# Cross attention on one Trainium2 core: row-tiled scores from unmasked queries, and softmax key sums by matmuls with ones

**Trace summary.** How to read it: one execution, slowest core, us unless ns; L and a number is a source line. 1 busy time by engine, 2 the same in 40 slices (tenths; PEclk the granted TensorE clock), 3 DMA queues, 4 the chain that set the end, 5 groups by cost and what they waited for, 6 DMA issues and landing times.

```text
span 367.0 us, 5524 instructions
## 1 busy us (share of the span) xinstructions
PE 279.9 (76%) x1541; PEld 199.9 (54%) x1541; DVE 204.9 (56%) x546; ACT 125.8 (34%) x347; POOL 113.8 (31%) x148
## 2 busy tenths in 40 slices
PE   0106569999999999997287799996788799999600
PEld 0004346676777777775165577774545466666300
DVE  2999758922334333333299977756578434433414
ACT  2552653113121211211065587765532133322000
POOL 3000610061154444323433133200100437674332
PEclk9999999999999999999589899999999999999955
DMA  6999980030021211201510000000200113231163
GB/s 223 434 421 423 423 316 2 0 89 14 0 73 59 71 57 59 74 30 46 184 61 1 0 3 2 0 0 3 100 16 0 52 52 99 88 97 63 62 222 135
DMA packets 10847, 37.19 MB, mean 101 GB/s; under 512 B 2880, under 2 KB 3904, under 8 KB 9536
## 3 DMA queue, kind: packets, MB, share of 16 engines
q1 hardware_dynamic: 5616, 24.70, 17.1%
q0 software_dynamic: 4224, 12.06, 10.4%
q10 hardware_dynamic: 976, 0.02, 0.1%
HBM read 28.66 MB, written 8.13 MB: 100 GB/s over the span
## 4 chain that ended last, share of the span: by engine, by line
PE 41%; DVE 23%; issue 14%; POOL 9%; DMA 6%; ACT 4%; SPq 1%; POOLq 0%; DVEq 0%; ACTq 0%
PE bank L751 16%; PE bank L770 9%; POOL yd L396 5%; PE bank L856 5%; PE bank L870 3%; PE bank L759 2%; DVE rows L987 2%; POOL rows L388 2%; DMA tmp<-yd 2%; DMA x<-in_x 2%; DVE quant L930 2%; PE bank L884 2%; DVE tmp L930 2%; DVE x L1352 2%; DVE st L934 2%
## 5 line engine op out<-in xcount | busy, mean ns | idle before, releaser
L751 PE MATMUL bank<-W,tmp 128*128 x232 | 79.6, 479 | 0.0
L770 PE MATMUL bank<-W,tmp 128*128 (+1 forms) x272 | 67.4, 380 | 0.0
L396 POOL DMA_INDIRECT yd<-tmp,goes_to x38 | 37.5, 987 | 73.5 <-DVE tmp L1303 73.5
L1296 DVE COPY tmp<-bank 128x384 f32<-128x384 f32 (+1 forms) x38 | 18.8, 494 | 70.2 <-PE bank L759 70.1
L751 PEld LDWEIGHTS bank<-W,tmp 128*128 128x128 f32 x232 | 41.2, 190 | 18.8 <-issue 6.9
L770 PEld LDWEIGHTS bank<-W,tmp 128*128 128x128 f32 x272 | 47.6, 190 | 4.4
L388 POOL DMA_INDIRECT rows<-xn,comes_from x38 | 36.7, 965 | 38.0 <-DVE comes_from L1270 22.3
L555 ACT ACTIVATE tmp<-bank 128x341 f32<-128x341 f32 (+1 forms) x36 | 15.6, 434 | 67.6 <-PE bank L751 67.6
L856 PE MATMUL bank<-ctx_n,W 128*128 (+1 forms) x128 | 34.4, 396 | 2.6 <-ACT W L632 1.8
L601 ACT ACTIVATE tmp<-bank,negmax 128x256 f32<-128x256 f32 x64 | 29.8, 472 | 18.0 <-DVE negmax L1375 18.0
L751 PE MATMUL bank<-W,xT 128*128 128x341 f32 (+1 forms) x96 | 32.7, 479 | 0.0
(11 more groups left out here) (171 smaller groups left out, 365.2 us busy)
## 6 DMA issues: line engine op xcount, KB each, us to landing
W<-in_w SPq DMA_DIRECT2D x4, 2132.0 KB, 21.9
W<-in_w SPq DMA_DIRECT2D x4, 1408.0 KB, 38.5
tmp<-yd SPq DMA_DIRECT2D x16, 256.0 KB, 4.8
xn<-rows POOLq DMA_DIRECT2D x4, 512.0 KB, 4.2
W<-in_w SPq DMA_DIRECT2D x1, 1066.0 KB, 10.5
ctx_t<-in_ctx_t SPq DMA_DIRECT2D x2, 512.0 KB, 6.3
x<-in_x SPq DMA_DIRECT2D x2, 512.0 KB, 8.1
ctx_n<-in_ctx_n SPq DMA_DIRECT2D x1, 1024.0 KB, 30.5
```

The source lines that it names most:

```text
L396: g.indirect_dma_start(out=l.yd, out_offset=bass.IndirectOffsetOnAxis(ap=goes_to[:, j:j + 1], axis=0), in_=yrow[t % 2], in_offset=None).th ...
L751: last = mm(ps[bank][:, 0:n], tokens, cols(w, k * l.per_kb + at, n), start=(k == 0), stop=(k == KB - 1))
L770: last = mm(bank, hT[t % 2][:, c, :], cols(w, l.down + c * D, D), start=(c == 0), stop=(c == C - 1))
L1296: v.tensor_copy(hT[t % 2][:, 0:l.chunks, :].rearrange("p c t -> p (c t)"), ps[5][:, 0:l.chunks * P]).then_inc(l.hT_by_dve, 1)
```

**Timings so far.**

- time, median of 3 runs: 372.83 us (371.63 to 373.27)
- profiled execution, its own time: 368.8 us
- span of the profiled execution: 367.0 us
- busy over the span: TensorE 279.9 us, VectorE 204.9, ScalarE 125.8, GpSimd 113.8
- 188 to 212 us (first part of the attention): VectorE busy 22.9 of 24.0 us, TensorE 19.3
- 212 to 248 us (its steady part): TensorE busy 35.6 of 36.0 us, VectorE 25.7
- TensorE's granted clock (full speed is 1.00): 1.00 from 188 to 200 us, 0.78 from 200 to 206, 0.94 from 206 to 212, then 1.00 to 266
- VectorE's multiply of values and weight (L1398): 3.8 us for 8, 476 ns each
- VectorE's add of it to x: 3.5 us for 4 and 2.5 us for 4
- VectorE's statistics of a tile (L934), from 190 to 300 us: 4.5 us for 12, 418 ns each
- ScalarE's exponentials (L601): 29.8 us for 64, and 12.8 us for 64 reads of the accumulator
- GpSimd's masking of queries (L447): 11.4 us for 6

**Computes.**

```python
def _L1_xattn_ref(q, k, v):            # q = layernorm(x); k = v = ctx_2048, all (4, 256, 256)
    N_HEADS = 8
    bs, width, T = q.shape
    S = k.shape[-1]
    ch = width // N_HEADS
    qh = q.reshape(bs * N_HEADS, ch, T)
    kh = k.reshape(bs * N_HEADS, ch, S)
    vh = v.reshape(bs * N_HEADS, ch, S)
    scale = 1.0 / math.sqrt(ch)
    attn = jnp.einsum('bct,bcs->bts', qh * scale, kh * scale)
    attn = jax.nn.softmax(attn, axis=-1)
    out = jnp.einsum('bts,bcs->bct', attn, vh)
    return out.reshape(bs, width, T)

x = x + jnp.tanh(g_xattn[0]) * _L0_xattn_ref(_layernorm(x, axis=-1), ctx_2048)
x = x + jnp.tanh(g_ffn[0]) * _L0_ffn_ref(_layernorm(x, axis=-1), ...)       # mixture of experts
x = x + jnp.tanh(g_xattn[1]) * _L1_xattn_ref(_layernorm(x, axis=-1), ctx_2048, ctx_2048)
x = x + jnp.tanh(g_ffn[1]) * _L1_ffn_ref(_layernorm(x, axis=-1), ...)       # mixture of experts
```

**Change tried.** The queries are no longer masked or staged. A head's score matmul reads only its own 32 rows of the normalised tile and of the keys, and the matmuls of two heads, which lie in different rows of the array and write different banks, alternate. The unit of the pipeline becomes two heads (16 units instead of 32): one maximum over four score blocks of 256, with one maximum for each head and query as before, four exponentials without an accumulated sum, one copy each by ScalarE and VectorE. The sums over the keys come from TensorE: matmuls of 32 columns of ones with the turned probabilities, which leave each head's sums on its 32 rows beside the values. VectorE inverts them there (128 x 256), multiplies, and GpSimd adds the result to x. Values are read straight from the transposed context. The matmuls that spread the inverses, ScalarE's copies of them, and the hardware loops of two iterations are gone. In the diff "..." stands for what is left out, removed function bodies for the most part.

```diff
--- before.py
+++ after.py
@@ -160,25 +160,18 @@
-        probs = [tmp[:, i * NT * D:(i + 1) * NT * D].rearrange("p (h t s) -> p h t s", h=QUADS, t=2)
-                 for i in range(2)]
+        probs = [tmp[:, i * QUADS * S:(i + 1) * QUADS * S].rearrange("p (h s) -> p h s", h=QUADS) for i in range(2)]
         probsT = [v.rearrange("p (h k t) -> p h k t", h=QUADS, k=2)
                   for v in (xT[:, :, :].rearrange("p k t -> p (k t)"), quant[:, :].bitcast(F32))]
-        qs = [W0[:, i * QUADS * S:(i + 1) * QUADS * S].rearrange("p (h t) -> p h t", h=QUADS) for i in range(2)]
-        q_first = [rows[1][:, i * D:(i + 1) * D] for i in range(2)]
         keys = ctx_n[:, :, :, :].rearrange("p b k s -> p (b k s)")
-        vs = [rows[1][:, (4 + i) * D:(5 + i) * D].rearrange("p (k w) -> p k w", k=2) for i in range(2)]
-        weight = rows[1][:, 6 * D:7 * D]
-        attn = rows[1][:, 7 * D:8 * D]
+        inverse_sum, attn = ([rows[1][:, (4 + 2 * n + i) * D:(5 + 2 * n + i) * D] for i in range(2)] for n in range(2))
-        of_head = sb("of_head", [P, QUADS])
@@ -206,10 +199,10 @@
-        negmax = [sb(f"negmax{i}", [P, QUADS, 2]) for i in range(2)]
...
+        negmax = [sb(f"negmax{i}", [P, QUADS]) for i in range(2)]
+        score = ctx.enter_context(nc.psum_tensor("score", [P, QUADS, 512], F32))
+        ps = [score[:, i, :] for i in range(QUADS)]
+        ps += [ctx.enter_context(nc.psum_tensor(f"bank{i}", [P, 512], F32)) for i in range(QUADS, 8)]
@@ -230,12 +223,10 @@
-        q_first_ready = sem("q_first_ready")
...
+        q_normed, s_psum, negmax_ready, exp_done, pT_psum, pT_by_dve, pT_by_act = (
+            sem(n) for n in ("q_normed", "s_psum", "negmax_ready", "exp_done", "pT_psum", "pT_by_dve", "pT_by_act"))
+        pv_psum, inverted, attn_ready, attn_added = (
+            sem(n) for n in ("pv_psum", "inverted", "attn_ready", "attn_added"))
@@ -431,38 +422,10 @@
             routed(L[0])
-            def stage_values(b, half):
...
             sum_pairs(L[0])
-            next_queries(1, 0)
...
+            for i in range(NT):
+                pool.wait_ge(attn_ready, i + 1)
+                g.tensor_tensor(x[:, i, :], x[:, i, :], attn[i % 2], ALU.add).then_inc(attn_added, 1)
             dispatch(L[1])
             routed(L[1])
@@ -590,56 +553,28 @@
             mixture(L[0])
-            def exps(g, h):
...
+            def exps(u):
+                act.wait_ge(negmax_ready, u + 1)
+                at_least(act, pT_psum, 2 * (u - 1))
+                for n in range(QUADS):
+                    last = s.activation(probs[u % 2][:, n, :], ps[u % 2 * 2 + n // 2][:, n % 2 * S:(n % 2 + 1) * S],
+                                        ACT.Exp, bias=negmax[u % 2][:, n:n + 1])
                 last.then_inc(exp_done, 1)
-            def drain(g, h):
...
+            def drain(u):
+                act.wait_ge(pT_psum, 2 * u + 1)
+                at_least(act, pv_psum, u // 2 - 1)
+                s.activation(probsT[u // 2 % 2][:, u % 2 * 2, :, :].rearrange("p k t -> p (k t)"), ps[4][:, :], ACT.Copy
                              ).then_inc(pT_by_act, 1)
-            def spread(g):
...
             square_root(3, ACT.Exp, slice(0, 2))
...
+            exps(0)
+            for u in range(1, 2 * NT):
+                exps(u)
+                drain(u - 1)
+            drain(2 * NT - 1)
             mixture(L[1])
@@ -842,75 +777,58 @@
                 stay_busy(4)
-            def scores(g, h):
...
+            def scores(u):
+                i = u // 2
+                pe.wait_ge(q_normed, i + 1)
+                if u == 0:
                     pe.wait_ge(ctx_n_in, 16)
-                if not (isinstance(g.t, int) and g.t == 0):
-                    pe.wait_ge(exp_done, g.t * QUADS + (h + 1 - QUADS))
+                at_least(pe, exp_done, u - 1)
                 for t in range(2):
-                    last = mm(ps[h][:, t * S:(t + 1) * S], qs[g.par][:, h, t * P:(t + 1) * P], keys[:, bass.ds(g.t * S, S)],
-                              start=True, stop=True)
+                    for h in range(u % 2 * 2, u % 2 * 2 + 2):
+                        r = slice(h * CH, (h + 1) * CH)
+                        last = mm(ps[h][:, t * S:(t + 1) * S], xn[r, i, t * P:(t + 1) * P], keys[r, i * S:(i + 1) * S],
+                                  start=True, stop=True)
                 last.then_inc(s_psum, 1)
-            def turn(g, h):
...
+            def turn(u):
+                pe.wait_ge(exp_done, u + 1)
+                for n in range(2):
+                    at_least(pe, pT_by_dve if n else pT_by_act, u)
+                    for k in range(2):
+                        for t in range(2):
+                            last = tr(ps[4 + n][:, k * S + t * P:k * S + (t + 1) * P],
+                                      probs[u % 2][:, 2 * n + t, k * P:(k + 1) * P], ident[:, :])
+                    last.then_inc(pT_psum, 1)
+            def values(i):
+                pe.wait_ge(pT_by_act, 2 * i + 2)
+                pe.wait_ge(pT_by_dve, 2 * i + 2)
+                at_least(pe, attn_ready, i - 1)
                 for k in range(2):
                     for h in range(QUADS):
-                        rows_h = slice(h * CH, (h + 1) * CH)
-                        last = mm(ps[6][rows_h, 0:S], vs[g.par][:, k, rows_h], probsT[g.par][:, h, k, :],
-                                  start=(k == 0), stop=(k == 1))
+                        last = mm(ps[6 + i % 2][h * CH:(h + 1) * CH, S:2 * S], ones[:, 0:CH],
+                                  probsT[i % 2][:, h, k, :], start=(k == 0), stop=(k == 1))
+                for k in range(2):
+                    for h in range(QUADS):
+                        at = i % 2 * P + h * CH
+                        last = mm(ps[6 + i % 2][h * CH:(h + 1) * CH, 0:S], ctx_t[:, i // 2, k, at:at + CH],
+                                  probsT[i % 2][:, h, k, :], start=(k == 0), stop=(k == 1))
                 last.then_inc(pv_psum, 1)
-                pe.wait_ge(inverted, g.t + 1)
...
+            scores(0)
+            scores(1)
+            for u in range(2, 2 * NT):
+                scores(u)
+                if u % 2 == 0 and u >= 4:
+                    values(u // 2 - 2)
+                turn(u - 2)
+            turn(2 * NT - 2)
+            values(NT - 2)
+            turn(2 * NT - 1)
+            values(NT - 1)
             pe.wait_ge(attn_added, NT)
             stay_busy(8)
@@ -1355,101 +1273,83 @@
             mixture(L[0])
-            mark(v.tensor_reduce(of_head[:, :], ident[:, :].rearrange("p (h c) -> p h c", c=CH), AX.X, ALU.add))
-            for i in range(2):
+            def prepare(i):
                 do(receive(L[0], i))
                 statistics(i)
+            def maximum(u):
+                dve.wait_ge(s_psum, u + 1)
+                at_least(dve, exp_done, u - 1)
+                v.tensor_reduce(negmax[u % 2][:, :], score[:, u % 2 * 2:u % 2 * 2 + 2, :].rearrange(
+                    "p h (t s) -> p (h t) s", t=2), AX.X, ALU.max, negate=True).then_inc(negmax_ready, 1)
+            def drain(u):
+                dve.wait_ge(pT_psum, 2 * u + 2)
+                at_least(dve, pv_psum, u // 2 - 1)
+                v.tensor_copy(probsT[u // 2 % 2][:, u % 2 * 2 + 1, :, :].rearrange("p k t -> p (k t)"), ps[5][:, :]
+                              ).then_inc(pT_by_dve, 1)
+            def finish(i):
+                dve.wait_ge(pv_psum, i + 1)
+                v.reciprocal(inverse_sum[i % 2], ps[6 + i % 2][:, S:2 * S]).then_inc(inverted, 1)
+                at_least(dve, attn_added, i - 1)
+                dve.wait_ge(inverted, i + 1)
+                v.scalar_tensor_tensor(attn[i % 2], ps[6 + i % 2][:, 0:S], tg[:, 1:2], inverse_sum[i % 2],
+                                       ALU.mult, ALU.mult).then_inc(attn_ready, 1)
+            for i in range(2):
+                prepare(i)
             rstd(1.0 / CH, 3, slice(0, 2))
-            normalise(3, lambda i: q_first[i], q_normed, range(2))
...
+            normalise(3, row_of, q_normed, range(2))
+            prepare(2)
+            maximum(0)
+            prepare(3)
+            maximum(1)
+            def among_waits(n):
+                if n in (0, 4):
+                    prepare(4 + n // 4)
+            rstd(1.0 / CH, None, slice(2, 4), among_waits)
+            maximum(2)
+            drain(0)
+            normalise(4, row_of, q_normed, range(2, 4))
+            maximum(3)
+            drain(1)
+            for i in (6, 7):
+                prepare(i)
+            maximum(4)
+            finish(0)
+            drain(2)
+            rstd(1.0 / CH, None, slice(4, NT))
+            normalise(5, row_of, q_normed, range(4, 6))
+            maximum(5)
+            drain(3)
+            maximum(6)
+            finish(1)
+            drain(4)
+            normalise(5, row_of, q_normed, range(6, 8))
+            for u in range(7, 2 * NT):
+                maximum(u)
+                if u % 2 == 0:
+                    finish(u // 2 - 2)
```

(128 more changed lines are left out.)

20 lines of the change are left out of this document (removed).

**Predicted.** In the steady attention TensorE was taken to set the pace before the change and VectorE after it. 372.8 - 1 (steady part) - 2.5 (head) + 1 (end) = 370.3 us, range 365 to 376.

**Effect.** New time over old: 1.0102, so slower.

The changed kernel takes 375.3 us (median of 18 runs, 373.8 to 377.38), the kernel before 372.0 us (18 runs, 369.6 to 374.19). The ratio is 1.0102, with a 95% interval of 1.008 to 1.0123: slower by 1%, about 3.3 us.

A forecast was written before the change was run, and what follows sets the result against it.

The forecast's parts named there:

- the steady part: Steady attention: the pace passes from TensorE to VectorE and hardly changes; some 5 tiles save 0.2 each, 1 us.
- the head: Start of the attention: stays VectorE's; reciprocals come in, additions to x and GpSimd's masking go; saves 2.5 us.
- the end: End of the attention: earlier statistics gain, sums, reciprocal and addition in sequence lose about as much; given 1 us more.
- TensorE's steady part: TensorE, steady tile: scores save 2.15 us, spreading 0.44, sums add 1.00; 7.16 falls to 5.57 us a tile.
- The price of the reciprocal: VectorE's new reciprocal of 256 elements: about 1.93 us, estimated at 7 ns an element from two smaller sizes.
- The steady tile: Steady attention: VectorE needs 6.6 us a tile, 7.0 expected with its wait for the longer value block.
- The low clock: Attention stage: TensorE, now with gaps, limits again at low clock, above 7.2 us a tile, about 376 us; slower 0.23.

**Why the prediction was wrong.**

The forecast was 370.3 us, 0.7% below the 372.8 us known then, with 365 to 376 us as the range. The range held the 375.3 us; the direction was wrong. Of its three terms, the steady part came out about right, and those of the head and the end failed.

**The main cause.** The change moves the inversion of the softmax sums from 8 numbers a row and tile to 256, and VectorE takes 1.76 us for each of the eight reciprocals, between a value block and the copies that TensorE waits for. With a multiplication of 0.43 us in its place and nothing else changed, the kernel took 367.7 us instead of 375.3, which is 1.0% (interval 0.3% to 1.8%) below the kernel before. So what the eight reciprocals take beyond a multiplication (8 x 1.33 = 10.7 us) cost 7.6 us, and without it the change would have been a gain of about 4 us. Runs of like clock say the same: 366.0 and 366.3 us against 373.8 to 374.8 at the higher mean clock, 369.2 and 369.6 against 375.1 to 377.4 at the lower.

**TensorE's steady part: right in kind, too low in size.** I expected the row-tiled scores to take half their time and the sums about what the values do. The sums did (1.07 and 0.90 us). The scores of two heads took 1.06 us together, where one head took 0.86 and two 1.72, which is six tenths and not half; and the 4.3 us a tile that I halved were busy time divided by tiles, while the scores had 3.65 us in the chain of a tile. With the reciprocals replaced TensorE alone set the pace, and a tile took 6.04 us, not the 5.57 that I had for it. Undoing the row tiling alone gave 380.0 us, 4.6 us more (3.5 by the ratios), so that part of the change works. The Trainium skill, in "TensorEngine Tiling (Array Packing)", PSUM Bottleneck, says that tiling speeds up TensorE but not the evacuation of PSUM. The trace agrees: VectorE's maxima, which read the scores from PSUM, still take 19.4 us for 16 after, against 21.5 us for 32 before.

**The price of the reciprocal: right.** From 198 ns for 8 elements and 253 ns for 16 I worked out 1.93 us for 256; it is 1.76, or (1757 - 198) / 248 = 6.3 ns an element, somewhat roughly, since the small ones read from SBUF and this one from PSUM. The Trainium skill, in "VectorE: DVE Perf Modes", First, the fixed hardware budget, has the reciprocal as an iterative divide with a repeat count of 8. If each repeat took one cycle at the 0.96 GHz that its Specifications give, an element would take 8.3 ns, an estimate from that page; the measured 6.3 is below it, and the measurement decides.

**The steady tile: nearly right.** I expected 7.0 us, set by VectorE waiting for the longer value block; it took 6.77, with the chain going back and forth between the two engines. The three tiles measured save 1.2 us instead of 0.5. With the reciprocals replaced they save 3.3, at 6.04 us a tile: here 1.33 us less on VectorE brought 0.73 us.

**The head: the step that failed first.** I wrote that the head stays VectorE's and credited 2.5 us to it, because the additions to x (6.0 us) and GpSimd's masking beside VectorE leave and the reciprocals come in. The head (from the square root at the start of the attention to the third value block) grew by 3.1 us in the traces, from 36.1 to 39.2 (38.5 and 39.3 in two other kernels with the same head). Of the eight additions only two stood in it, one of 1.27 and one of 1.09 us, and two reciprocals of 1.76 us took their place: VectorE's busy time stayed at 32.1 us, and its idle time went from 3.9 to 7.1 us. I had taken saved work on VectorE as saved time, and credited to the head what was saved over the whole stage. Nor did the head stay VectorE's: of the chain of waits in it 24.9 of 39.2 us lay on TensorE, against 9.2 of 36.1 before, and 13.5 us of it without a break, at a granted clock of 0.50 for nearly all of them. With the first two reciprocals alone replaced by multiplications, VectorE was busy 29.9 us, the head took 36.7 us and the kernel 373.2 us. So what the two take beyond a multiplication (2 x 1.33 us) is worth 2.1 us by the medians. They stand in one line with TensorE's work, as VectorE idles 1.6 and 2.7 us before them, waiting for the value block.

**The end: a loss too small by far.** I gave it a loss of 1 us. From the sixth value block to the second mixture it grew by 5.4 us in the traces (from 10.4 + 6.7 to 12.8 + 9.7 us). Before, the inverse was worked out beside the turning, from sums that ScalarE had kept, and was ready with the value block; after, the end of the stage is one line: sums and values, reciprocal, multiplication, addition on GpSimd. With the reciprocals replaced, the same two parts took 10.3 + 7.4 us, 4.8 us less; 2.7 us of that are the two reciprocals themselves, and 1.4 us go with the clock, as the last sums and values took 2.0 us there instead of 3.4. Putting only the last copy ahead of the reciprocal of the tile before it changed nothing (375.0 us), since the last reciprocal then came later.

**The low clock: named as the way to a slower kernel, real, and only in part priced.** I had written that TensorE at the low clock would become the limit again, above 7.2 us a tile, and make 376 us. The steady tile stayed at 6.77 us, at full clock. But in the head the granted clock was 0.66 instead of 0.95 and TensorE was the limit for 13.5 us, and at the end the clock was 0.58 from 258 to 260 us and 0.50 from 266 to 268. Sixteen extra transposes in the first gap of the head and sixteen in its last part raised its mean clock to 0.81, and the head took 38.7 us, no less than the 38.5 us of another run without them; the kernel took 374.1 us. But the larger gap, of 4.2 us, was not filled, and the clock behind it stayed at 0.50, so this settles little. While the clock was up, before 199 us, the chain lay on VectorE for the most part. Twenty-eight transposes at the end brought the kernel to 373.9 us, 1.4 us below 375.3, with the last value block and the transposes ahead of the second mixture at full speed. The intervals of both runs overlap with the changed kernel's. In the traces the last sums and values went from 3.4 us to about 2.0, but so they did in the run that had its extra transposes in the head alone; only the fall from 4.59 to 3.06 us for the 24 transposes is peculiar to this run. Whether a full clock through the whole head would give more stays open: no run had one, and the run with full-row scores and a clock of 0.87 had more work for TensorE besides.

**The account.** By medians, row tiling gives 4.6 us and the reciprocals take 7.6, each from four runs of the kernel compared, so that either is good to a microsecond or so (by the ratios 3.5 and 7.7). That is 3.0 of the 3.3 us. The other parts (no masking, no accumulator reads, longer value blocks, additions on GpSimd, no loops) and the clock were not told apart; together they make up the rest.

**What to carry to other kernels.**

An operation of VectorE with a cost per element far above the others' (here 1.76 us against 0.43 for a multiplication of the same size) must be placed before it is priced. The same 1.33 us were worth 0.73 us in each steady tile, where TensorE's own work became the limit without them, and about 1 us each in the head, where the two engines waited for each other. A transformation that makes a reduction's result ready later (sums that come with the values instead of ahead of them) puts everything that is done with it into one line at the end of the pipeline, however well it hides in the steady part. And a credit for work taken away counts only where that work stands: read the instructions of the head from the timeline before giving the head its share.

**What the hardware showed that I had not expected.**

With row-tiled scores the clock granted to TensorE stayed at 0.50 (1.2 GHz) though the engine was busy without a gap. The changed kernel from 194 to 206 us:

```profile
194.00:200.00 6.00, 6.00 (x25) 4.07 (x26) 5.45 (x26) 2.17 (x5) 0.00 (x0) 0.50 0.00 1
200.00:206.00 6.00, 6.00 (x40) 3.51 (x43) 5.77 (x11) 3.63 (x9) 0.00 (x0) 0.50 0.00 0
```

With the same matmuls over all 128 rows it was granted 1.00 from 194 to 200 us, busy for 5.33 of the 6 us. What went before differed too: from 188 to 194 us the row-tiled kernel was busy for 2.25 us, the other for 5.23. In the steady part, from 224 to 254 us, the row-tiled kernel had 1.00 as well, busy for 5.0 to 5.6 of each 6 us. So the busy time of a stretch alone does not tell which clock is granted in it. The Trainium skill, in "TensorE: Matmul & The Clock Gate", What's actually happening, calls the throttled state the default, which activity releases. Row-tiled scores by themselves do not bring the clock down: in the kernel with 16 extra transposes early in the head it was 1.00 from 188 to 196 us with such scores among the work, TensorE being busy for 6.6 of the 8 us, and it was 0.50 from 198 us on, after the engine had been idle for 3 us. Whether they delay its rise no run here shows.

The mean clock also goes with the time from run to run. Of 19 runs of the kernel before, the six with a mean clock of 0.953 or more took 369.4 to 371.4 us, and the thirteen below 0.94 took 371.8 to 373.9 us. Of 18 runs of the changed kernel, the seven with 0.925 or more took 373.8 to 374.8 us, and the eleven with 0.917 or less 375.1 to 377.4 us.
